# Even tiles first in the second layer, raw copies of shared PSUM banks at a round's end, and an earlier load of row words

**Profile.** One profiled execution on the slowest core, in us unless ns is written; L12 is line 12 of the kernel. 1 busy time (PEld: TensorE's weight loads), 2 busy tenths in 40 slices (PEclk: granted clock), 3 DMA queues, 4 the chain that ended last, 5 costly groups with the idle time before them and its releaser, 6 DMA issues.

```text
span 1052.7 us, 25017 instructions
## 1 busy us (share of the span) xinstructions
PE 1019.0 (97%) x11000; PEld 733.2 (70%) x11000; DVE 715.4 (68%) x938; ACT 255.2 (24%) x509; POOL 109.6 (10%) x97
## 2 busy tenths in 40 slices
PE   7999899998999999999999979999999999999998
PEld 5555699998999999999999934444444444444443
DVE  5787799997889999899998879999321121121122
ACT  6888655541041010401010134444000000000000
POOL 2333000010000000000000045554100000000000
PEclk8999999999999999999999989999999999999999
DMA  7888699993010000100010046665311111111111
GB/s 241 290 297 288 173 280 238 243 188 130 2 35 2 31 6 2 35 2 35 2 32 2 2 113 151 151 158 140 90 40 60 40 40 60 40 40 56 45 40 40
DMA packets 80366, 101.64 MB, mean 97 GB/s; under 512 B 52128, under 2 KB 55312, under 8 KB 80267
## 3 DMA queue, kind: packets, MB, share of 16 engines
q1 hardware_dynamic: 76523, 93.33, 31.6%
q10 hardware_dynamic: 3744, 6.82, 1.8%
HBM read 74.36 MB, written 13.68 MB: 84 GB/s over the span
## 4 chain that ended last, share of the span: by engine, by line
PE 81%; DMA 9%; ACT 4%; DVE 3%; issue 1%; SPq 1%; POOL 0%; ACTq 0%; DVEq 0%; POOLq 0%
PE ps L1403 28%; PE ps L1322 13%; PE ps L1320 12%; PE ps L1323 12%; PE ps L1225 5%; PE ps L1226 5%; PE ps L1227 5%; DMA slots<-in_adj_dram 4%; DMA adjT<-aux 3%; DVE work L981 2%; ACT slots L767 1%; ACT work L693 1%; ACT aux L693 1%; DMA work<-r_rows 0%; DMA work<-in_L_gnn_W_dram 0%
## 5 line engine op out<-in xcount | busy, mean ns | idle before, releaser
L981 DVE SCALAR_TENSOR_TENSOR work<-work,words,adjT 128x1664 f32<-128x1664 f32 x208 | 406.0, 1954 | 36.1 <-PE ps L1323 28.5
L1403 PE MATMUL ps<-slots,adjT 128*128 128x512 f16 x1352 | 294.6, 379 | 0.0
L1403 PEld LDWEIGHTS ps<-slots,adjT 128*128 128x128 fp8e4 x1352 | 130.0, 96 | 164.5
L1320 PE MATMUL ps<-work 128*128 128x129 f16 x1352 | 236.0, 220 | 8.8 <-DVE work L981 5.2
L1320 PE MATMUL ps<-slots,work 128*128 128x129 f16 x1352 | 234.6, 219 | 4.4 <-DVE work L981 3.1
L1322 PE MATMUL ps<-work 128*128 128x129 f16 x1352 | 235.9, 223 | 0.0
L1323 PE MATMUL ps<-work 128*128 128x129 f16 x1352 | 235.9, 219 | 0.0
L1322 PE MATMUL ps<-slots,work 128*128 128x129 f16 x1352 | 234.5, 223 | 0.0
L1323 PE MATMUL ps<-slots,work 128*128 128x129 f16 x1352 | 234.4, 218 | 0.0
L1183 DVE SCALAR_TENSOR_TENSOR work<-ps,rcnt,work 128x512 f32<-128x512 f32 x26 | 19.5, 751 | 232.1 <-PE ps L1403 232.1
L1320 PEld LDWEIGHTS ps<-work 128*128 128x128 bf16 x1352 | 132.5, 98 | 10.4 <-issue 6.6
(11 more groups left out here) (138 smaller groups left out, 990.5 us busy)
## 6 DMA issues: line engine op xcount, KB each, us to landing
slots<-in_adj_dram SPq DMA_DIRECT2D x25, 767.5 KB, 5.8
slots<-in_adj_dram SPq DMA_DIRECT2D x15, 896.0 KB, 5.1
aux<-in_adj_dram SPq DMA_DIRECT2D x10, 896.0 KB, 5.1
z_rows<-work ACTq DMA_DIRECT2D x26, 256.0 KB, 3.5
work<-z_rows SPq DMA_DIRECT2D x26, 256.0 KB, 2.7
aux<-in_x_dram SPq DMA_DIRECT2D x25, 256.0 KB, 4.3
work<-in_x_dram SPq DMA_DIRECT2D x25, 256.0 KB, 3.3
out_dram<-work SPq DMA_DIRECT2D x25, 256.0 KB, 2.0
```

The source lines that it names most:

```text
L981: nc.vector.scalar_tensor_tensor(out=Pt[:, s, :], in0=R[:, r % 2, :], scalar=words[:, 1, h, i + s * Q:i + s * Q + 1], in1=adjT[:, i, c * C ...
L1320: nc.tensor.matmul(acc(r, m), p_hi, high, start=(fst and m % TPB == 0), stop=False, skip_group_check=True)
L1403: ins = nc.tensor.matmul(ps[:, s, :], edges, y16[:, 0:H, j // 2 + j % 2 * Q, part, :], start=(j == 0 and part == 0), stop=(j == NT - 1 and ...
```

**Timings so far.**

| | us |
|---|---|
| median of three runs | 1057.48 |
| the profiled execution's own time | 1054.55 |
| its span | 1052.7 |
| PE busy | 1019.0 (97%) |
| PEld busy | 733.2 (70%) |
| DVE busy | 715.4 (68%) |
| ACT busy | 255.2 (24%) |
| POOL busy | 109.6 (10%) |

**Reference program.**

```python
# layer 0
h = relu(layernorm(x))
hw = (h @ W).reshape(-1, 4, 128)
scores = leaky((sum(hw * a_self) [i] + sum(hw * a_neighs) [j]) * adj)   # per head
attention = softmax(where(adj > 0, scores, -9e15))
x = x + einsum('hij,jhf->ihf', attention, hw)
# layer 1
h = relu(layernorm(x))
keep = adj & (cumsum(adj) <= 64)
xj = leaky((keep @ h / max(count, 1)) @ W_nb.T + b_nb)
xi = leaky(h @ W_line.T + b_line)
x = x + xi + where(count > 0, xj, 0)
```

**Modification.** Three things move. At a round's end (all rounds but the last) ACT copies the two shared banks raw, sums of weights included, into `slots`, and the denominators, the reciprocal and the scaling follow in later steps. Row words of the third round are loaded while six units of odd rows are still to come. The second layer's tiles go in the order 0 to 25 of the slots (even nodes first) rather than in pairs; tiles 0 to 2 get x added and statistics taken in the last round, tiles 0 and 1 also their normalisation and low parts, and tile 0 is transposed by DMA as the others are, no longer on TensorE.

```diff
+        OWN_AT = [4, 6, 8]
+        KH_LOW_AT = [5, 7, 9, 11, 12, 13, 15, 17, 18, 19, 21, 23, 25]
...
+                if u == NT - 6:
+                    sp.wait_ge(s_p, NT)
+                    load_r(2)
                 if u + 2 < NT:
                     load_odd(u + 2)
                 transpose_odd(u)
-            sp.wait_ge(s_p, NT)
-            load_r(2)
...
+            load_again(0)
+            load_again(1)
+            sp.wait_ge(s_xo, 1)
+            load_again(2)
+            for t in range(2):
+                transpose_parts(t)
+            sp.wait_ge(s_p, STEPS)
+            load_again(3)
...
+            def copy_shared(r):
+
+                h, c = ORD[r]
+                act.wait_ge(s_pe, (r + 1) * NT)
+                for b in range(OWN, NB):
+                    m0, m1 = b * TPB, min(b * TPB + TPB, Q)
+                    nc.scalar.activation(slots[:, h, c * Q + m0:c * Q + m1, :],
+                                         ps[:, BANKS[r % 2][b], 0:(m1 - m0) * FA].rearrange("p (m f) -> p m f", f=FA),
+                                         ACT.Copy).then_inc(s_evs, 1)
...
             def all_banks(r):
-                shared_banks(r)
-                normalise(r, range(OWN), s_ev)
+                copy_shared(r)
+                for b in range(OWN):
+                    own_bank(r, b)
+                shared_tiles(r)
...
-                    if t == 0 and r:
-                        denominators(r - 1)
-                    if r in (3, 5) and t % 2:
-                        kh_low((r + 1) // 2, kh_order(t // 2))
+                    if t == 1 and r:
+                        own_denominators(r - 1)
+                    if t == 2 and r:
+                        shared_denominators(r - 1)
+                    if t == 3 and r:
+                        reciprocals(r - 1)
+                    if r in (3, 5) and t in KH_LOW_AT:
+                        kh_low((r + 1) // 2, kh_order(KH_LOW_AT.index(t)))
...
-                    if r == ROUNDS - 1 and t == NT - 4:
-                        x1_variance(0, 0)
+                    if r == ROUNDS - 1 and t in (8, 11, 22):
+                        x1_variance((8, 11, 22).index(t))
+                    if r == ROUNDS - 1 and t in (9, 12, 24):
+                        coefs(*divmod((9, 12, 24).index(t), 2), LN_A)
+                    if r == ROUNDS - 1 and t in (10, 13):
+                        hn_low((10, 13).index(t))
...
-            denominators(ROUNDS - 1)
-            normalise(ROUNDS - 1, 0)
-            hT_low(0, 0, LN_A)
-            normalise(ROUNDS - 1, 1)
-            normalise(ROUNDS - 1, 2)
-            x1_variance(0, 1)
-            coefs(0, 1, LN_A)
-            hn_low(1)
-            x1_variance(1, 0)
-            coefs(1, 0, LN_A)
+            last_denominators()
+            for b in (1, 2, 0):
+                normalise(ROUNDS - 1, b)
...
-            transposes(0, 0, LN_A)
-            products(0, 0)
+            pe.wait_ge(s_ev, (2 * H - 1) * OWN)
+            products(0)
             pe.wait_ge(s_ev, 2 * H * OWN)
-            pe.wait_ge(s_evs, 2 * H * SHARED)
             for t in range(1, NT):
-                products(t // 2, t % 2)
+                products(t)
```

More of the change, by code:

```diff
@@ L183, in w_part @@
             return w_line16[k // 2][:, k % 2:KT * KT // 2:2, part, :]
-        c_adj = view(work, 2 * CW, NP, dt=I32)
-        c_keep8 = view(work, 2 * CW + NP, NP, dt=U8)
+        c_adj = view(work, 2 * CW + MQ, NP, dt=I32)
+        c_keep8 = view(flat_slots[:, H, :], 2 * C, NP, dt=U8)
         count = view(flat_slots[:, H, :], 0, NP + 4, dt=U8)
@@ L196, in gnn_two_layers, with x_again, x_again_loaded @@
         Y_BANK, Z_BANK = (3, 7), (4, 6)
-        T_BANK = 2
+        def x_again(t):
+            return hn_c2[:, 1, :] if t == 1 else x_c2[t % 2]
+        def x_again_loaded(t):
+            return HALVES * (Q - 1 + NR) if t == NT - 1 else (t // 2 + 1) * HALVES
         xb = view(aux, 0, 2, C)
@@ L347, in gnn_two_layers @@
         s_evs = sem("shared_bank_copied")
+        s_nsh = sem("shared_tiles_normalised")
         c_adjs = sem("c1_adj_loaded")
@@ L386, in ln_buffers @@
                 return hn_a[:, s, :], hT16_a[:, s, :, :], ps[:, s, :]
-            return hn_c2[:, s, :], hT16_c2[:, s, :, :], ps[:, T_BANK, :]
+            return hn_c2[:, s, :], hT16_c2[:, s, :, :], None
         def transposed(t):
-            return (t // 2 + t % 2) * HALVES
+            return (t // 2 + 1) * HALVES
         LATE = Q - 4
@@ L439, in _, with load_x @@
         def _(sp):
-            def load_x(i, s, semaphore):
+            def load_x(i, s):
                 for a, b in ROWS if is_last(i, s) else [(0, P)]:
-                    dst = xb[a:b, s, :] if semaphore is s_x else x_c2[s][a:b, :]
-                    sp.dma_start(dst, node_rows(x, i, s, 0, C, a, b)).then_inc(semaphore[s], HALVES)
+                    sp.dma_start(xb[a:b, s, :], node_rows(x, i, s, 0, C, a, b)).then_inc(s_x[s], HALVES)
             def load_adj(i, b, g):
@@ L458, in stage_a @@
                         sp.wait_ge(s_xpad, 1)
-                    load_x(ni, ns, s_x)
+                    load_x(ni, ns)
                 if not early(i):
@@ L462, in stage_a @@
                 load_adj(i, 0, s)
-            load_x(0, 0, s_x)
+            load_x(0, 0)
             W_rows = W.rearrange("(k p) n -> p k n", p=P)
@@ L520, in _, with load_again, transpose_parts @@
             load_w_line(1)
-            load_x(0, 0, s_x2)
-            sp.wait_ge(s_p, 2 * H * NT)
-            load_x(0, 1, s_x2)
+            def load_again(t):
+                for a, b in ROWS if t == NT - 1 else [(0, P)]:
+                    sp.dma_start(x_again(t)[a:b, :], node_rows(x, t % Q, t // Q, 0, C, a, b)) \
+                      .then_inc(s_x2[t % 2], HALVES)
+            def transpose_parts(t):
+                s = t % 2
+                sp.wait_ge(s_lo, LN_A + t + 1)
+                if t > 1:
+                    sp.wait_ge(s_yz, t - 1)
+                sp.dma_start(hT16_c2[:, s, :, :].rearrange("p a (k n) -> p (a k) n", n=P), hn16_c2[:, s, :],
+                             transpose=True).then_inc(s_tr[s], HALVES)
+            load_again(0)
[6 more added lines that the diff above has]
+            load_again(3)
             sp.dma_start(bline, b_line.rearrange("(a n) -> a n", a=1).to_broadcast([P, C])).then_inc(s_bl, HALVES)
-            sp.wait_ge(s_p, STEPS)
             sp.wait_ge(s_flag, 1)
@@ L529, in _ @@
             with sp.If(many > 0):
+                sp.wait_ge(s_pe, STEPS)
                 def c1(i, b, first, last):
@@ L541, in reload @@
                 sp.wait_ge(s_xo, t - 1)
[L542 to L553, removed]
+                load_again(t)
+            for t in range(4, 6):
                 reload(t)
-            for t in range(1, NT):
+            for t in range(2, NT):
                 transpose_parts(t)
@@ L628, in _, with add_x @@
               .then_inc(s_ctopa, 1)
[L630 to L633, removed]
+            def add_x(t):
+                pool.wait_ge(s_x2[t % 2], x_again_loaded(t))
+                o = tile_of(slots, t)
+                nc.gpsimd.tensor_tensor(o, by_head(x_again(t)), o, ALU.add).then_inc(s_xo, 1)
             pool.wait_ge(s_ev, (2 * H - 1) * OWN)
-            pool.wait_ge(s_evs, (2 * H - 1) * SHARED)
-            add_x(0, 0)
+            pool.wait_ge(s_nsh, 2 * H - 1)
+            for t in range(3):
+                add_x(t)
             pool.wait_ge(s_flag, 1)
@@ L643, in _, with add_z @@
                 pool.wait_ge(c_gev, UNITS)
[L645 to L649, removed]
-                                        ALU.add).then_inc(s_zo, 1)
[L652 to L657, removed]
+            def add_z(t):
+                s = t % 2
+                pool.wait_ge(s_zl, t + 1)
+                if t > 1:
+                    pool.wait_ge(s_zs[s], t // 2 * HALVES)
+                nc.gpsimd.tensor_tensor(by_head(zo[:, s, :]), by_head(zl[:, s, :]), tile_of(slots, t),
+                                        ALU.add).then_inc(s_zo, 1)
+            add_x(3)
             for t in range(NT):
+                if t + 4 == Q:
+                    pool.wait_ge(s_ev, 2 * H * OWN)
+                    pool.wait_ge(s_evs, 2 * H * SHARED)
                 if t + 4 < NT:
-                    add_x((t + 4) // 2, t % 2)
-                add_z(t // 2, t % 2)
+                    add_x(t + 4)
+                add_z(t)
         @block.scalar
@@ L773, in shared_banks, with own_bank, shared_tiles @@
                 normalise(r, range(OWN, NB), s_evs)
+            def copy_shared(r):
[6 more added lines that the diff above has]
+                                         ACT.Copy).then_inc(s_evs, 1)
+            def own_bank(r, b):
+                act.wait_ge(s_rden, r + 1)
+                normalise(r, [b], s_ev)
+            def shared_tiles(r):
+                h, c = ORD[r]
+                act.wait_ge(s_evs, (r + 1) * SHARED)
+                for m in range(OWN * TPB, Q):
```

(135 more changed lines are left out.)

**Effect.** The kernel now needs 1.3% less time.

The kernel after takes 1042.86 us (median of four runs, 1042.07 to 1045.37) against 1057.89 us (1052.73 to 1058.74): a ratio of 0.9865, 95% interval 0.9836 to 0.9895, or 15.0 us less. The two profiled executions, 1054.55 and 1042.44 us, differ by 12.1 us, and so do their spans (1052.7 and 1040.6). The traces account for these 12.1 us; the profiled run of before lies 3.3 us under the median of its own kernel, and for those 3 us there is no trace.

The account below looks back on a forecast made before the run. TensorE, busy 97% of its span, was taken as the bound. Gains of 7 + 1 + 3.5 + 10 less 3.5 us made 18, kept as 17 for handover slips: 1040.5 us, range 1033 to 1048.

Parts of the forecast that it names:

- TensorE's stop after the last round: At the last round's end, having two tiles ready removes about 7 us of gap and 3 us of half rate.
- Round ends from the fourth round on: Raw copies of two shared banks need no denominator and land earlier; 7 us gained in the rounds from the fourth on.
- First round end: At the end of the first round, the changed round end gains 1 us.
- Row words of the third round: Loading them earlier may give 4 us back, less what the transfer costs the odd rows: 3.5 us net.
- Half rate after that wait: After the third round's row-word wait, TensorE runs at half rate for some 3 us; given no separate gain.
- Last round: Two more tile statistics, two low parts of 0.7 us and three pairs of coefficients add 3.5 us.

**Why the prediction was right in its time and wrong in its early steps.**

The time predicted, 1040.5 us with a range of 1033 to 1048, stands against 1042.86 us measured. Two causes of about equal net size make the gain. The largest single change is that TensorE no longer stops after the last attention round: in the kernel before, 12.1 us passed between the rounds' end and the second tile's products, of which one tile's products filled about 5; after, 5.6 us pass. With the half rate behind it this gives 9.6 us, but a last round that is 3.3 us longer pays for it. The second cause is the round ends, where the fourth to seventh rounds became 5.7 us shorter; with the old ends put back into the new kernel these rounds took their 239.89 us again, to the hundredth. With the rounds' changes made alone, and the old order of tiles kept, the stop was 12.1 us again and the kernel took 1046.75 us against 1059.37 us: 8.9 us less in the traces (5.7 in the fourth to seventh rounds, 1.6 in the third), of 12.1 us for the whole change. So the new order of the second layer adds 3.2 us in the traces, or 4.9 us when the part before the third round, which differs by 1.7 us, is left aside.

- **TensorE's stop after the last round: 10 us predicted (7 of gap, 3 of half rate), 9.6 measured.** This step was right. With two tiles' parts transposed before the rounds end, TensorE runs from the last round into the products with 0.2 us between. The granted clock never falls there, and the matmuls that took 0.43 us (1.2 GHz) take 0.22 us (2.4 GHz). The forecast counted 14 of them; the chain shows twelve at 0.43 us and two partly slowed, and the 14 together took 6.0 us where 3.0 would do.
- **Round ends from the fourth round on: 7 us predicted.** The fourth to seventh rounds together went from 239.89 to 234.22 us, 5.7 us. The fourth and the sixth gained 2.3 us each, as forecast; the fifth and the seventh gained 0.5 us each where "about 1 us each" was put. The last round's own end is not in that figure; with the rounds' changes alone that round was 0.4 us shorter. The mechanism was right and the size about 1 us too high. Two copies of 0.66 us in sum stand where a line of three denominator sums, a reciprocal and thirteen scaled copies (3.5 us) stood ahead of the next head's values; the scaling follows later.
- **First round end: 1 us predicted, not seen in the time.** From its first to its last product the second round did become 1.2 us shorter (57.39 to 56.18 us). But the third round needs all odd rows, which come by load, cast and transposing DMA. It started at 242.55 us with the old ends put back, and at 243.10 and 241.06 us in two executions of one program with the new ones.
- **Row words of the third round: 3.5 us predicted. This step failed in its size.** It read VectorE's wait of 3.36 us for the row words as time that an earlier load would give back almost whole, with half a microsecond off for the odd rows. With the load early VectorE still waited 1.67 us there, now for the odd rows' last transposing DMA. That DMA took 2.7 us to land in the kernel before, at 237.85 us, and 3.6 to 4.5 us in the five other traces, at 240.87 to 242.91 us. In two traces of the new kernel whose second rounds began within 0.1 us of each other, the third round started at 241.06 us with the early load and at 242.80 us with the late one: 1.7 us. With the late load the whole kernel took 1041.17 us, no more than the 1042.86 us that another set of runs gave with the early one, so the time does not show even that. What makes the odd rows land later stays open; the moved load alone is not it, as they landed at 240.91 us with the late load and at 240.87 us with the early one. A wait put down to the last of several releasers says only that this one came last, and removing it is worth no more than the distance to the next.
- **Half rate after that wait: named with the row words and not priced apart, and 1.6 us did come.** The third round went from 63.50 to 61.89 us. It did so with the late load as well (61.89) and nearly so with the old round ends (62.05), so neither part alone is needed for it. Whether either causes it is not shown: the kernel before has one trace, and with the late load TensorE waited 2.9 us there, about as long as before (3.0 us), and kept its clock.
- **Last round: 3.5 us added predicted, 3.3 measured on balance**, since 0.4 us or so came back at its own end. The 3.5 was not a sum: two statistics at 1.3 us and two low parts at 0.7 us already make 4.0. Two kinds of cost make the measured figure: the statistics and low parts on VectorE, which has 0.29 us to spare in a step, and GpSimd's three adds beside it. With these adds emptied the round was 1.6 us shorter, and VectorE's products beside them took 1.95 us in place of 2.70. The Trainium skill, page "VectorE: DVE Perf Modes", section "Two Vector instructions with no wait between them", says that an instruction with two tensor inputs in SBUF reads the second through an interface that VectorE shares with GpSimd. The product reads two such tensors, and its 2.70 us beside the adds agrees; no run here tells that interface apart from another shared resource.

The sum predicted, 17 us, holds an error that is nearly hidden: 3.5 + 1 us of early gains, of which the 1.6 us of half rate came, while the part before the third round became 1.5 us longer. The medians moved by 15.0 us and the two traces by 12.1, and for the 3 us between there is no trace, so that the time lies this near to the forecast is in part luck. The part before the third round ended at 241.1 to 243.1 us in six traces, late or early whatever the round ends and the row words did, so differences of 2 us there are not read as an effect. What lengthens the other runs of the kernel before by some 3 us over its profiled one stays open.

**What to carry to other kernels.**

Where one engine is busy 97% of the span, look at the few places where it changes its work. Count both the gap and the matmuls at half rate behind it, and have the first two units of the next stage ready before the last stage ends. When a bank that others wait for must be emptied, copy it raw and scale it later: the copy then hangs on no other result. Before moving a load because its wait is the last to end, look for the second to last, and ask whether the moved transfer delays it. Where two executions of one program differ by 2 us at a point, read no difference of that size there as an effect.

**What the runs showed of the hardware.**

- The same wait did not always cost the clock. At the third round's start TensorE waited 3.0 us in the kernel before, and the granted clock was 0.50 for the two microseconds from 245 us; with the late row words in the new kernel it waited 2.9 us and kept 1.00. The rows, of before and then of the new kernel with late row words (busy times of the engines in a stretch, then PEclk, DMA share, GB/s):

```profile
245.00:247.00 2.00, 2.00 (x21) 2.00 (x19) 1.03 (x1) 2.00 (x9) 0.00 (x0) 0.50 1.06 422
```

```profile
244.90:246.90 2.00, 2.00 (x35) 2.00 (x36) 1.79 (x2) 0.00 (x0) 0.00 (x0) 1.00 1.04 369
```

  So 21 matmuls ran in one stretch of 2 us and 35 in the other, after almost the same idle time. At the first round's start all six traces show the same wait of 3.26 us; behind it the granted clock fell to 0.50 in four of them, and stayed at 1.00 in the kernel before and in that with the rounds' changes alone. The first matmul with its wait and the busy times of 2 us behind it, in the kernel before and then in the new kernel with the old round ends:

```profile
122.53 0.22 PE L1320 MATMUL ps<-work 128*128 128x129 f16 x1 [3.26 <-DVE work L973]
122.50:124.50 2.00, 1.97 (x35) 2.00 (x36) 2.00 (x3) 2.00 (x4) 0.00 (x0) 1.00 0.30 39
```

```profile
122.78 0.27 PE L1338 MATMUL ps<-work 128*128 128x129 f16 x1 [3.26 <-DVE work L994]
122.80:124.80 2.00, 2.00 (x20) 2.00 (x21) 2.00 (x2) 2.00 (x4) 0.00 (x0) 0.50 0.36 47
```

  The first round took 58.6 us in the two traces without the fall and 59.9 to 60.2 us in the four with it. What decides between the two is not shown.
- GpSimd's add of 128x512 elements takes 1.2 us with no product of VectorE beside it (in the new kernel with the first three adds emptied, at 602.69 us), 1.54 us as a single one in the kernel before, and 2.4 us on average (7.20 / 3; 1.6 us the first, 2.8 us the other two) when three follow each other. VectorE's product beside these three rises by 38% on average, from 1.95 to 2.70 us.
